# Shared expert's gate and up products computed with the weights stationary and the hidden units on partitions

**Profile.** One profiled execution on the slowest core, in us unless ns is written; L12 is line 12 of the kernel. 1 busy time (PEld: TensorE's weight loads), 2 busy tenths in 40 slices (PEclk: granted clock), 3 DMA queues, 4 the chain that ended last, 5 costly groups with the idle time before them and its releaser, 6 DMA issues. The chain is left out here.

```text
span 2874.3 us, 49502 instructions
## 1 busy us (share of the span) xinstructions
PE 2461.0 (86%) x8580; PEld 1362.0 (47%) x8581; DVE 1821.7 (63%) x7091; ACT 1303.3 (45%) x4282; POOL 960.9 (33%) x1214
## 2 busy tenths in 40 slices
PE   4997999759981998999849993778799999999995
PEld 2554555435550664555425551444445555555552
DVE  5887999879988566999969995527512222222221
ACT  1007999748874005999938885641000000000000
POOL 0105666447752004666447761000011111112110
PEclk9999999979995999999969996878899999999998
DMA  4007788558872006888658882110552443244223
GB/s 147 26 23 234 265 260 269 170 176 305 305 244 82 23 23 200 264 262 264 213 205 305 301 286 72 43 44 6 200 196 45 132 143 102 54 122 124 53 44 76
DMA packets 136852, 453.28 MB, mean 158 GB/s; under 512 B 19825, under 2 KB 43794, under 8 KB 136702
## 3 DMA queue, kind: packets, MB, share of 16 engines
q0 software_dynamic: 69664, 328.90, 36.6%
q1 hardware_dynamic: 67122, 123.66, 13.3%
HBM read 418.18 MB, written 38.30 MB: 159 GB/s over the span
## 5 line engine op out<-in xcount | busy, mean ns | idle before, releaser
L949 POOL DMA_INDIRECT lg_hse<-hs_table,src_columns x368 | 353.3, 960 | 446.5 <-POOLq L806 302.8
L1047 PE MATMUL lg_ps<-hd_parts,lg_ohT 128*128 x2208 | 439.5, 329 | 47.6 <-ACT lg_ohT L1095 27.4
L1147 DVE CUSTOM_DVE_ANT_0 lg_tt<-lg_tt,lg_arow 128x96 f32<-128x96 f32 x2208 | 409.0, 247 | 0.0
L1047 PEld LDWEIGHTS lg_ps<-hd_parts,lg_ohT 128*128 128x128 bf16 x2208 | 208.2, 97 | 309.2 <-issue 195.1
L2459 ACT ACTIVATE h<-h 128x512 f32<-128x512 f32 x46 | 28.9, 629 | 705.3 <-DVE h L2494 705.3
L1051 PE MATMUL lg_ps<-lg_hse,ident 128*128 128x388 f32 x736 | 300.6, 490 | 0.0
L2380 PE MATMUL routed_psG<-expert_weights,h 128*128 x552 | 250.0, 603 | 11.6 <-issue 11.6
L1312 PE MATMUL ag_ps<-expert_weights 128*128 128x388 f32 x736 | 242.9, 493 | 11.7 <-ACT expert_weights L1327 11.7
L1312 PE MATMUL ag_ps<-ag_msg,ag_oh 128*128 128x388 f32 x736 | 242.8, 493 | 11.7 <-ACT ag_msg L1327 11.7
L2415 PE MATMUL routed_psY<-expert_weights,h 128*128 x736 | 246.5, 488 | 2.5 <-DVE h L2508 2.5
L2380 PE MATMUL routed_psU<-expert_weights,h 128*128 x552 | 244.5, 592 | 0.0
(11 more groups left out here) (408 smaller groups left out, 4021.4 us busy)
## 6 DMA issues: line engine op xcount, KB each, us to landing
lg_dstrow<-sorted_dst SPq DMA_DIRECT2D x184, 128.0 KB, 4.9
expert_weights<-in_L_ffn_Wu_dram SPq DMA_DIRECT2D x9, 1536.0 KB
expert_weights<-in_L_ffn_Wg_dram SPq DMA_DIRECT2D x9, 1536.0 KB
expert_weights<-in_L_ffn_Wd_dram SPq DMA_DIRECT2D x9, 1536.0 KB
hs_table<-proj_row SPq DMA_DIRECT2D x20, 388.0 KB, 2.3
lg_hse<-hs_table,src_columns POOLq DMA_INDIRECT x368, 5.2
Wd<-in_L_gnn_Wdst_dram SPq DMA_DIRECT2D x2, 2304.0 KB, 8.7
Ws<-in_L_gnn_Wsrc_dram SPq DMA_DIRECT2D x2, 2304.0 KB, 14.1
```

The costliest lines, as they stand in the source:

```text
L949: self.pool.indirect_dma_start(self.hse[:, k, j, :], None, self.K.hs_tab, bass.IndirectOffsetOnAxis(ap=self.K.srccol[:, 2 * n + j:2 * n + ...
L1047: last = pe.matmul(ps[q][j][:, a, 0:HW], ohT[:, k % ONEHOT_SLOTS, j * P:(j + 1) * P], K.hdp[:, bass.ds(b, 1), part_, a * HW:(a + 1) * HW], ...
L1147: last = dve.tensor_tensor_reduce(out=t4[:, x // HH, cols], in0=t4[:, x // HH, cols], in1=arow[:, x // HH % 2, cols], scale=1.0, scalar=0. ...
```

**Timings so far.**

| | before |
|---|---|
| median of three runs | 2878.01 us (2874.36 to 2879.77) |
| profiled execution, its own time | 2876.0 us |
| span of the profiled execution | 2874.3 us |
| granted TensorE clock, mean | 0.932 |
| TensorE busy / VectorE busy / ScalarE busy | 86% / 63% / 45% |
| first and last gate product of the shared expert | 1777.1 and 2018.2 us |
| VectorE passes per tile: gate bias, up bias, multiplication | 0.69 us each |
| ScalarE per tile: silu 128x512, copy of the transposed result | 0.63 us, 0.60 us |
| weight load of 128x128 float32 | 190 ns |

**Task.**

```python
sh = jax.nn.silu(xt @ sWu + sbu) * (xt @ sWg + sbg)
y = y + sh @ sWd + sbd
```

**Modification.** The weight blocks of 128x128 become the stationary operand, and the 128 tokens of a tile the moving one, so that the result has hidden units on partitions and tokens along the row: 24 matmuls of 128 columns in place of 6 of 512. The two biases become one value per partition, loaded as columns. The silu takes the bias of the up product with it, in four pieces, straight from the product's bank; the multiplication adds the gate's bias, in four pieces, and writes what the down product reads. The transposition, its copy and the two bias additions are gone. The gate product's bank and the operand of the down product are doubled.

```diff
+    for name, at in COLUMNS:
+        sp.dma_start(K.W[:, 0, BR + at:BR + at + KH], A["L0_ffn_s" + name].rearrange("(c p) -> p c", p=P),
+                     allow_slow_non_contiguous=True).then_inc(K.shared_in, 16)
...
         def product(ps, at, i):
-            for c in range(KC):
-                last = pe.matmul(ps[:, :], self.xT[:, i, c, :], K.W[:, 0, at + c * HID:at + (c + 1) * HID],
-                                 start=(c == 0), stop=(c == KC - 1))
+            for c in range(KH):
+                for j in range(KC):
+                    cols = at + j * HID + c * P
+                    last = pe.matmul(ps[:, c * P:(c + 1) * P], K.W[:, 0, cols:cols + P], self.xT[:, i, j, :],
+                                     start=(j == 0), stop=(j == KC - 1))
...
         def gate(i):
             pe.wait_ge(self.xT_made, i + 1)
             if i == 0:
                 pe.wait_ge(K.shared_in, LOADS)
-            else:
-
-                pe.wait_ge(self.gated, i)
-            product(self.psG, WG, i).then_inc(self.gate_made, 1)
+            if i >= 2:
+
+                pe.wait_ge(self.actT_made, i - 1)
+            product(self.psG[:, i % 2, :], WG, i).then_inc(self.gate_made, 1)
 
         def up(i):
             if i > 0:
 
-                pe.wait_ge(self.biased, i)
+                pe.wait_ge(self.silu_made, i)
             product(self.psU, WU, i).then_inc(self.up_made, 1)
-
-        def turn_act(i):
...
         def silu(i):
-            act.wait_ge(self.biased, i + 1)
-            act.activation(self.su[:, :], self.su[:, :], ACT.Silu).then_inc(self.silu_made, 1)
-
-        def take_act(i):
...
+            act.wait_ge(self.up_made, i + 1)
+            if i == 0:
+                act.wait_ge(K.shared_in, LOADS)
+            else:
+
+                act.wait_ge(self.actT_made, i)
+            for c in range(KH):
+                cols = slice(c * P, (c + 1) * P)
+                last = act.activation(self.su[:, cols], self.psU[:, cols], ACT.Silu, bias=K.W[:, 0, BR + c:BR + c + 1])
+            last.then_inc(self.silu_made, 1)
...
-        def add_gate_bias(i):
...
-        def add_up_bias(i):
...
-        def multiply(i):
-            dve.wait_ge(self.gated, i + 1)
-            dve.wait_ge(self.silu_made, i + 1)
-            if i > 0:
-
-                dve.wait_ge(self.act_turned, i)
-            dve.tensor_tensor(self.aa[:, :], self.gg[:, :], self.su[:, :], ALU.mult).then_inc(self.act_made, 1)
+        def multiply(i):
+            dve.wait_ge(self.gate_made, i + 1)
+            dve.wait_ge(self.silu_made, i + 1)
...
+            if i >= 2:
+
+                dve.wait_ge(self.y_made, i - 1)
+            for c in range(KH):
+                cols = slice(c * P, (c + 1) * P)
+                at = BR + HID + c
+                last = dve.scalar_tensor_tensor(out=self.aT[:, i % 2, c, :], in0=self.psG[:, i % 2, cols],
+                                                scalar=K.W[:, 0, at:at + 1], in1=self.su[:, cols], op0=ALU.add,
+                                                op1=ALU.mult)
+            last.then_inc(self.actT_made, 1)
...
             i = p // 3
-            if p % 3 == 0:
-                add_gate_bias(i)
-            elif p % 3 == 1:
-                add_up_bias(i)
-            else:
+            if p % 3 == 2:
                 multiply(i)
                 if i > 0:
                     add_y(i - 1)
```

More of the change, by code:

```diff
@@ L1520 @@
 BR = WD + KH * DM
+COLUMNS = (("bu", 0), ("bg", HID))
 MATRICES = (("Wu", WU, KC, HID), ("Wg", WG, KC, HID), ("Wd", WD, KH, DM))
@@ L1530, in shared_weights @@
                      A["L0_ffn_s" + dram].rearrange("(k p) n -> p k n", p=P)).then_inc(K.shared_in, 16)
-    for name, at, w in BIASES:
+    for name, at in COLUMNS:
+        sp.dma_start(K.W[:, 0, BR + at:BR + at + KH], A["L0_ffn_s" + name].rearrange("(c p) -> p c", p=P),
+                     allow_slow_non_contiguous=True).then_inc(K.shared_in, 16)
+    for name, at, w in BIASES[2:]:
         sp.dma_start(K.W[:, 0, BR + at:BR + at + w], bcast(A["L0_ffn_s" + name], P)).then_inc(K.shared_in, 16)
@@ L1560, in __init__ @@
             sem(n) for n in ("x_used", "xn_made", "turned", "xT_made", "logits_made"))
[L1561 to L1564, removed]
+        (self.gate_made, self.up_made, self.silu_made, self.actT_made, self.y_made, self.y_taken, self.rows_done,
+         self.acc_in) = (
+            sem(n) for n in ("gate_made", "up_made", "silu_made", "actT_made", "y_made", "y_taken", "rows_done",
+                             "acc_in"))
         (self.iotas, self.exp_ready, self.scores_made, self.chosen, self.counted, self.tables_made, self.onehots_made,
@@ L1579, in __init__ @@
         pen = Arena(K.pen[:, :])
-        self.su, self.gg, self.aa = (pen.take([P, HID]) for _ in range(3))
-        self.aT = Arena(K.pen_first[:, :, :].rearrange("p c l -> p (c l)")).take([P, KH, P])
+        self.su = pen.take([P, HID])
+        self.aT = pen.take([P, 2, KH, P])
         route = Arena(K.lg[:, :, :].rearrange("p g x -> p (g x)"))
@@ L1612, in __init__ @@
         self.psY = ctx.enter_context(nc.psum_tensor("head_psY", [P, 2, 512], F32))
-        self.psG, self.psU, self.psA, bank = (
-            ctx.enter_context(nc.psum_tensor(f"head_ps{n}", [P, 512], F32)) for n in ("G", "U", "A", "L"))
+        self.psG = ctx.enter_context(nc.psum_tensor("head_psG", [P, 2, 512], F32))
+        self.psU, bank = (ctx.enter_context(nc.psum_tensor(f"head_ps{n}", [P, 512], F32)) for n in ("U", "L"))
         self.psL = bank[:, 0:NT * NE]
@@ L1747, in gate @@
                 pe.wait_ge(K.shared_in, LOADS)
-            else:
-                pe.wait_ge(self.gated, i)
-            product(self.psG, WG, i).then_inc(self.gate_made, 1)
+            if i >= 2:
+                pe.wait_ge(self.actT_made, i - 1)
+            product(self.psG[:, i % 2, :], WG, i).then_inc(self.gate_made, 1)
         def up(i):
             if i > 0:
-                pe.wait_ge(self.biased, i)
+                pe.wait_ge(self.silu_made, i)
             product(self.psU, WU, i).then_inc(self.up_made, 1)
-        def turn_act(i):
-            pe.wait_ge(self.act_made, i + 1)
-            if i > 0:
[L1763 to L1766, removed]
         def down(i):
@@ L1775, in down @@
                     cols = WD + c * DM + a * HALF
-                    last = pe.matmul(self.psY[:, a, 0:HALF], self.aT[:, c, :], K.W[:, 0, cols:cols + HALF],
+                    last = pe.matmul(self.psY[:, a, 0:HALF], self.aT[:, i % 2, c, :], K.W[:, 0, cols:cols + HALF],
                                      start=(c == 0), stop=(c == KH - 1))
@@ L1809, in pe @@
                 gate(i)
-                if i > 0:
-                    turn_act(i - 1)
             elif p % 3 == 1:
@@ L1815, in pe @@
                 down(i - 1)
-        turn_act(NT - 1)
         down(NT - 1)
@@ L1905, in act @@
                 scores()
-            i = p // 3
-            if p % 3 == 0 and i > 0:
-                take_act(i - 1)
-            elif p % 3 == 1:
-                silu(i)
-        take_act(NT - 1)
+            if p % 3 == 1:
+                silu(p // 3)
     def dve(self, dve):
@@ L1970, in half @@
                 layer_norm(s - 1)
-        def add_gate_bias(i):
+        def multiply(i):
             dve.wait_ge(self.gate_made, i + 1)
+            dve.wait_ge(self.silu_made, i + 1)
             if i == 0:
                 dve.wait_ge(K.shared_in, LOADS)
-            dve.tensor_tensor(self.gg[:, :], self.psG[:, :], K.W[:, 0, BR + HID:BR + 2 * HID], ALU.add)\
-               .then_inc(self.gated, 1)
-        def add_up_bias(i):
-            dve.wait_ge(self.up_made, i + 1)
-            dve.tensor_tensor(self.su[:, :], self.psU[:, :], K.W[:, 0, BR:BR + HID], ALU.add).then_inc(self.biased, 1)
-        def multiply(i):
-            dve.wait_ge(self.gated, i + 1)
-            dve.wait_ge(self.silu_made, i + 1)
-            if i > 0:
-                dve.wait_ge(self.act_turned, i)
-            dve.tensor_tensor(self.aa[:, :], self.gg[:, :], self.su[:, :], ALU.mult).then_inc(self.act_made, 1)
+            if i >= 2:
[7 more added lines that the diff above has]
+            last.then_inc(self.actT_made, 1)
         def add_y(i):
```

**Estimate beforehand.** No engine was taken as full in the head stage; a ring of waits across engines bound it. 30 us from eight steps and some 6 us behind, not all of it sure, made 34 us less: 2844 us, range 2812 to 2874.

**Effect.** Run time went down by 1.3%.

The kernel after takes 2838.61 us (2837.02 to 2840.14, four runs) where the kernel before, run beside it, takes 2876.19 us: a ratio of 0.9868, 95% interval 0.9851 to 0.9885, or 37.6 us less. The span of the profiled execution went from 2874.3 to 2835.5 us.

What follows compares the result with a forecast made beforehand.

Steps and rivals of the forecast that it cites:

- the order of waits: Head stage: VectorE would wait for TensorE only in every third step, for an earlier silu, so norms can run ahead.
- a ring of four parts: Head stage: norms, squares/roots/copy, logits/product, then bias addition holding the next norms; TensorE waits 44 us in nine waits.
- The prediction's first term: Head stage: a step of two products takes 17 instead of 21 us over eight steps, 30 us less.
- The 21 us: Head stage before the change: length of a step of two products until 1945, read from 1890.96 to 1911.96.
- The 17 us: Head stage after the change: expected step length, since silu and the down product still tie the engines.
- The forecast of 13 us for a step without waits: Head stage: about 13 us of TensorE work a step, without waits and with the engine at full clock throughout.
- the down product would keep some steps long: Head stage: the wait for the down product stays and still ties the engines, so 17 us a step.
- TensorE's work came out even: Shared expert products: TensorE itself hardly gains; 48 passes take about 5.4 us against 5.32, balanced by the transposes that go.
- The rival of the prediction: TensorE products: weight loads not hidden, 0.19 us a pass, 9.2 us a product, time near 2912 us; slower given 0.13.
- The shorter VectorE work: Behind the eight steps, ahead of the tables: some 6 us less, not all perhaps taken by the routed experts' start.
- the full clock: TensorE in the head stage: assumed throughout for the 13 us of work a step without waits.

**Why the prediction was right.**

The prediction was 34 us less, 2844 us with a range of 2812 to 2874; measured were 37.6 us less and 2838.6 us. Point by point:

- **The main cause is the order of waits, as forecast, not the work.** In the kernel before, VectorE stood idle at each bias addition for the product of the same step. In even steps that product stood behind the logits, the logits behind ScalarE's copy of the turned tokens, the copy behind ScalarE's squares and roots, and those behind VectorE's norms, which in turn stood behind the bias addition: a ring of four parts that ran one after another, 20 to 22 us in five of the eight steps up to the last tile but one. With nothing but VectorE's waits put back into the kernel after, it took 2874.4 us, 0.9993 of the kernel before; with the waits of the even steps alone 2875.3 us; with those of the odd steps alone 2840.6 us.
- **The turned product is one way out of the ring, not the only one.** The old product, with its transposition and its bias additions, took 2846.9 us once VectorE's additions and multiplication and ScalarE's silu stood one step later: 29 of the 37.6 us. The remainder is 3.4 us in the stretch of the norms, where TensorE was busy for 118.2 us with the old product and 114.5 us with the turned one, and 3.7 us behind it. It goes with the product's new form; which of its parts gives it is not shown.
- **The gain per step came out, the two lengths did not.** The prediction's first term was a step of two products falling from 21 to 17 us, eight times, set at 30 us (eight times 4 us are 32). Logits to logits over these eight steps the mean was 19.6 us before and 15.3 us after, so 4.3 us a step. The 21 us came from one long step: TensorE did not wait in every step, as the prediction read, since the logits at 1809.72 came without a wait, at the end of a step of 14.0 us. The 17 us was a judgement with no sum behind it, so that the difference fits this well is partly luck. The forecast of 13 us for a step without waits did come out: one such step took 12.8 us. It was also right that the down product would keep some steps long: it still is waited for in its own step, and where that step is an even one the old ring is there. At 1885.30 in the profile after, VectorE gets on after waiting for the down product, its norms end at 1890.4, ScalarE's copy starts at 1894.5, and the logits start at 1895.37 after 4.08 us of idle time. The only other gap of that size at the logits of this stretch, 6.26 us ahead of 1849.11, also follows a down product in an even step.
- **TensorE's work came out even, as forecast.** A product of 48 passes of 128 columns takes 5.52 us (forecast 5.4) where 12 passes of 512 took 5.32. Each pass has its own weights; a load is recorded with 190 ns in the kernel before and with some 206 ns in the stretch after, yet the passes follow each other every 0.115 us (5.52 / 48), so the loads are hidden. The rival of the prediction, loads that are not hidden, 9.2 us a product and 2912 us in all, did not happen (48 passes of 0.19 us would be 9.1 us). The Trainium skill, page "TensorE: Matmul & The Clock Gate", section "Step-by-step: what each phase is for", says that the weights of the next matmul are loaded while the present one runs. The trace agrees: 0.115 us a pass. The loads are hidden with little to spare: at the rate of the wide passes 128 columns take 0.111 us (5.32 / 12 / 4), and the logits' passes of only 16 columns, each with its own weights, still took 0.117 us (1.41 / 12).
- **The shorter VectorE work mattered less than forecast.** Behind the last logits 6 us were expected from it and 3.4 us came, and even these are not shown to be its doing: that stretch took 118.7 us before and 115.3 us after, and still 116.0 us with more than the saved work put back on VectorE, ScalarE and TensorE and no wait; what shortened it stays open. VectorE's part per tile did shrink, from three passes of 0.69 us to four of 0.28 us each in a row (1.12 us), but with that work put back the kernel still took 2846.2 us, 7.6 us more. Of the 8.7 us between the two profiled spans, 3.8 us lie in the stretch of the norms, 3.3 us of them busy time of TensorE, which has the added transpositions, and 0.5 us its idle time, and 2.7 us lie ahead of the first product, where no work was added.
- **What made the sum larger than forecast** are the steps ahead of the last logits: 34.7 us in place of 30. Of these, 21.9 us are idle time of TensorE that went, and 12.8 us are busy time, at a granted clock of 0.89 where it was 0.82. With the waits put back, both return: 37.6 us idle, 128.6 us busy, 0.82. The forecast spoke of the full clock but set no term for it; the idle time alone does not reach its 30 us.

The page "Perfetto Trace Analysis" of the Trainium skill, section "Optimization Strategy", says that a gap that keeps coming back can mean too few SBUF or PSUM buffers for the next tile. Here it meant something else: with the second bank for the gate product in place, the waits alone brought the gap at the logits back (4.6 us and 4.4 us in two neighbouring steps), and with the old single bank a later place for VectorE's and ScalarE's parts gave 29 us.

**What to carry to other kernels.**

When engines run fixed lists beside each other, look for a wait on a product of the same step: follow TensorE's idle time to its releaser, the releaser's idle time to its own, and see whether the chain comes back to TensorE within one step. If it does, moving one member a step later, so that it waits only for what is already done, can be worth more than shortening one: here the later place alone gave 29 us, and the shorter work with the waits kept gave 1.5 us, which is not clear of nothing. Test it by putting the wait alone back, without the work; here that took back 35.8 of the 37.6 us.

**What the runs showed of the hardware.**

The price of the idle gaps on TensorE was more than the gaps. With the even steps' waits put back, after 4.61 us without work, the logits took 2.33 us and the product behind them 8.05 us; in the kernel after, behind a gap of 1.07 us at 1865.78, they took 1.51 and 5.60 us. The last gap alone does not tell the price, as another gap of 1.07 us in the kernel after shows:

```profile
1815.73 1.51 PE L1730 MATMUL head_psL<-logits,expert_weights 128*128 128x16 f32 x12 [1.07 <-ACT expert_weights L1874]
1817.09 7.23 PE L1746 MATMUL head_psG<-expert_weights 128*128 128x128 f32 x48
```

The logits ran at a granted clock of 1.00 and the product at 0.76, with no gap between them. The granted clock of the whole stretch, a mixture of the levels 1.2 and 2.4 GHz, was 0.82 of the full clock with the long gaps and 0.89 without most of them. With VectorE's waits put back into the kernel after, the same 791 matmul records of TensorE were busy for 128.6 us in place of 114.5 us: 14.1 us of busy time for no work.

Four passes of 128 columns in place of one of 512 took VectorE 1.12 us instead of 0.69 for the multiplication, and ScalarE 1.14 us instead of 0.63 for the silu, read at 1880.26 and 1879.03 us of the profile after. The passes are not alike otherwise: the new ones also add the bias and read the product's bank. What either costs the whole kernel is not shown, since no run changes it alone.
